# A patch-embedding, attention and mixture-of-experts block: dense transfers moved to ScalarE's queue, sorted blocks alone in SyncE's, dense rounds begun first, and first-layer weights centred instead of block means

## What was changed

Five parts. (1) Spreads of dense weights and stores of dense results are started from ScalarE's queue, a spread as one whole quad (two transfers) instead of four shares of two; SyncE keeps block loads, and reads places for six blocks at a time. (2) Block work in the rounds runs `SKEW` = 4 rounds behind the dense work, so there are four rounds without blocks at the start and four more without dense work at the end. (3) The second batch of dense weights is saved after the first 24 blocks are started, and turned in round 6. (4) The dense choices of the first batch are taken in two steps of the first stage instead of four, one step later. (5) The first-layer weights, times gamma, are multiplied by the centring matrix once in the set-up, and the blocks' means are no longer taken: a block's rows are only scaled.

```diff
 SyncE
-                for c in range(2):
-                    spread_weights(c)
-                save_weights(1)
                 sp.wait_ge(table_loaded, 16)
                 ...
-                AHEAD = 3
-                for k in range(AHEAD):
-                    load_group(k)
-                for c in range(2, SHARES + 1):
-                    spread_weights(c)
-                for r in range(TURNS):
-                    u, e = divmod(r, E)
-                    load_group(r + AHEAD)
-                    if e % 2 == 0 and r // 2 + SHARES + 1 < SHARES * DENSE:
-                        spread_weights(r // 2 + SHARES + 1)
-                    if e == 6 and u > 0:
-                        sp.wait_ge(sum_ready, E * u)
-                        sp.dma_start(out_dense[u - 1, :, :], ...)
+                for first in range(0, NB, READ):          # READ = 6
+                    if first == SLOTS:
+                        for batch in range(1, DENSE_BATCHES):
+                            save_weights(batch)
+                    load_blocks(first, min(first + READ, NB))
 TensorE, set-up
+                def centre_first_layers():
+                    pe.wait_ge(setup_vec, SETUP_GAMMA)
+                    for part in range(2):
+                        some = slice(E // 2 * part, E // 2 * part + E // 2)
+                        last = nc.tensor.matmul(w1_banks[part], center, w1_gamma[:, some, :]..., start=True, stop=True)
+                    last.then_inc(setup_mm, 1)
 TensorE, ScalarE and VectorE, rounds
-                for r in range(TURNS + 4):
+                for r in range(TURNS + SKEW + 4):         # SKEW = 4
+                    k = r - SKEW                          # block work takes k for r
 ScalarE
+                def spread_weights(u):
+                    act.wait_ge(w_saved, 16 * SAVES * (u // BATCH + 1))
+                    wait(act, weighted_ready, E * (u - 1))
+                    for half in range(2):
+                        rows = w_rows[E * half:E * half + E, u, :, :].rearrange("e k n -> e (k n)")
+                        act.dma_start(wb[u % 2][D * half:D * half + D, :, :],
+                                      rows.unsqueeze(0).to_broadcast([D, E, T])).then_inc(wb_loaded[u % 2], 16)
+                def store_dense(u):
+                    act.wait_ge(sum_ready, E * u + E)
+                    act.dma_start(out_dense[u, :, :], result[u % 2][:, :]).then_inc(out_stored[u % 2], 16)
 ...
+                    if r == 0:
+                        spread_weights(0)
+                    if e == 4 and u + 1 < DENSE:
+                        spread_weights(u + 1)
+                    if e == 6 and 0 < u < DENSE:
+                        store_dense(u - 1)
 VectorE
-                def take_stats(b):
-                    nc.vector.bn_stats(stats[b % 2][:, :], block_rows[s][:, 0:D])
-                def take_mean(b):
-                    nc.vector.bn_aggr(mean_var[b % 2][:, :], stats[b % 2][:, :])
-                def norm_block(k, n, b):
+                def scale_block(k, n, b):
                     nc.vector.tensor_scalar(normed[k % 2][:, n, :, :], rows[:, 0:D].unsqueeze(1).to_broadcast([P, 2, D]),
-                                            mean_var[b % 2][:, 0:1], rows[:, RSTD:RSTD + 1], ALU.subtract, ALU.mult)
+                                            rows[:, RSTD:RSTD + 1], None, ALU.mult)
-                for batch in range(DENSE_BATCHES):
-                    turn_weights(batch)
-                blocks_of_round(-1, 0)
+                steps(step, {-1: set_up_attention, NQ + 1: turn_first_weights})
+                    if r == SKEW + 2:
+                        turn_weights(DENSE_BATCHES - 1)
```

More of the change, by code:

```diff
@@ L57, in vit_block_program @@
     SLOTS = 24
+    READ = 6
+    SKEW = 4
     SAVE_START = 6
@@ L120, in vit_block_program @@
         qk_bank, b1_bank, br_bank = banks[3:6]
+        w1_banks = banks[6:8]
         tok_w_loaded, weights_loaded, expert_weights_loaded = (
@@ L235, in vit_block_program @@
         ROUTE_START = BATCH + 1
-        DENSE_START = SPARSE + BATCH + 1
+        DENSE_START = SPARSE + BATCH + 2
         def sorting(t):
@@ L245, in dense_routing @@
             b, phase = divmod(t - DENSE_START, BATCH)
-            return (b, phase) if b >= 0 else (None, -1)
+            return (b, phase) if b >= 0 and phase < 2 else (None, -1)
         EMBED = (range(0, 2), range(2, 3), range(3, 4), range(4, KC))
@@ L275, in vit_block_program @@
         block_pair = [sb(f"block_pair{s}", [P, PAIR_COLS]) for s in range(SLOTS)]
-        stats = [sb(f"stats{s}", [P, 6]) for s in range(2)]
-        mean_var = [sb(f"mean_var{s}", [P, 2]) for s in range(2)]
         normed = [sb(f"normed{s}", [P, GROUP, 2, D]) for s in range(2)]
@@ L292, in vit_block_program @@
         gelu_ready = sem("gelu_ready")
-        SHARES = E // 2
-        wb_loaded = [sem(f"wb_loaded{c}") for c in range(2 * SHARES)]
+        wb_loaded = [sem("wb_loaded0"), sem("wb_loaded1")]
         y_done = sem("y_done")
@@ L300, in vit_block_program @@
         block_stored = [sem(f"block_stored{s}") for s in range(SLOTS)]
-        stats_ready, mean_ready, normed_ready = sem("stats_ready"), sem("mean_ready"), sem("normed_ready")
+        normed_ready = sem("normed_ready")
         normed_T_done, normed_T_ready = sem("normed_T_done"), sem("normed_T_ready")
@@ L396, in save_weights, with load_blocks @@
                                          w_turned[r:r + ROUTES, :, 0:last_n - first_n]).then_inc(w_saved, 16)
[L398 to L414, removed]
+                def load_blocks(first, end):
+                    pieces = block_places[0:1, 2 * first:2 * end].rearrange("o (b k) -> o b k", k=2)
                     rows = places(pieces[:, :, 0], (PAIRS * CAP_BLOCKS + PAIRS - 1) * P * ROW)
                     weights = places(pieces[:, :, 1], PAIRS * P * PAIR_COLS)
-                    for b, row, weight in zip(group(k), rows, weights):
+                    for b, row, weight in zip(range(first, end), rows, weights):
                         s = b % SLOTS
+                        wait(sp, block_stored[s], 16 * (b // SLOTS))
                         sp.dma_start(block_rows[s][:, :], rows_at(row)).then_inc(block_loaded[s], 16)
@@ L422, in load_group @@
                             .then_inc(block_loaded[s], 16)
-                sp.wait_ge(tok_done, NQ)
                 save_weights(0)
-                for c in range(2):
-                    spread_weights(c)
-                save_weights(1)
                 sp.wait_ge(table_loaded, 16)
@@ L432, in _ @@
                 sp.wait_ge(rows_scattered, 16 * SPARSE * PIECES)
-                AHEAD = 3
-                for k in range(AHEAD):
-                    load_group(k)
-                for c in range(2, SHARES + 1):
-                    spread_weights(c)
-                for r in range(TURNS):
-                    u, e = divmod(r, E)
-                    load_group(r + AHEAD)
-                    if e % 2 == 0 and r // 2 + SHARES + 1 < SHARES * DENSE:
-                        spread_weights(r // 2 + SHARES + 1)
-                    if e == 6 and u > 0:
-                        sp.wait_ge(sum_ready, E * u)
-                        sp.dma_start(out_dense[u - 1, :, :], result[(u - 1) % 2][:, :]).then_inc(out_stored[(u - 1) % 2], 16)
+                for first in range(0, NB, READ):
[3 more added lines that the diff above has]
+                    load_blocks(first, min(first + READ, NB))
                 sp.wait_ge(sum_ready, E * DENSE)
@@ L467, in first_biases @@
                         last = nc.tensor.matmul(b1_bank[:, e:e + 1], w1_sb[0:D, e, :], beta[0:D, :], start=True, stop=True)
+                    last.then_inc(setup_mm, 1)
[3 more added lines that the diff above has]
+                        some = slice(E // 2 * part, E // 2 * part + E // 2)
+                        last = nc.tensor.matmul(w1_banks[part], center, w1_gamma[:, some, :].rearrange("p e h -> p (e h)"),
+                                                start=True, stop=True)
                     last.then_inc(setup_mm, 1)
@@ L613, in step @@
                             .then_inc(var1_done, 1)
+                    if late:
+                        centre_first_layers()
                     if att:
@@ L723, in _ @@
                 pe.wait_ge(xc2_ready, NQ)
-                for r in range(TURNS + 4):
-                    if 0 <= r - 3 < TURNS:
-                        pair_second_layers(r - 3)
+                for r in range(TURNS + SKEW + 4):
+                    k = r - SKEW
+                    if 0 <= k - 3 < TURNS:
+                        pair_second_layers(k - 3)
                     if 0 <= r - 2 < TURNS:
                         second_layer(r - 2)
[L729 to L734, removed]
+                    if 0 <= k < TURNS:
+                        turn_blocks(k)
+                    if 0 <= k - 4 < TURNS:
+                        turn_back(k - 4)
+                    if 0 <= k - 1 < TURNS:
```

(74 more changed lines are left out.)

## The computation

```python
h = patches(x) @ tok_W.T + tok_b                 # 128 images, 196 patches each, 768 values to 64
h = concatenate([cls_tok, h], axis=1)            # 197 tokens an image
h = h + attention(layernorm(h), Wq, Wk)          # one head, d = 64, values are the input itself
u = layernorm(h)
mu = mean(u); var = mean((u - mu)**2)            # the ffn normalizes its input once more
xn = (u - mu) * rsqrt(var + eps) * gamma + beta
top_vals, top_idx = top_k(xn @ Wr + br, 2)       # 2 of 8 experts for each token
w = softmax(top_vals)
for e in range(8):                               # hidden width 128
    y += (gelu(xn @ W1[e] + b1[e]) @ W2[e] + b2[e]) * w_full[e]
h = h + y
```

## The kernel as it stood

| what | value |
|---|---|
| median of three runs | 877.74 us |
| the profiled execution, its own time | 876.48 us |
| its span in the profile | 874.7 us |
| TensorE matmuls (PE), busy | 721.4 us, 82% |
| TensorE weight loads (PEld), busy | 437.0 us, 50% |
| VectorE (DVE), busy | 628.9 us, 72% |
| ScalarE (ACT), busy | 538.7 us, 62% |
| GpSimd (POOL), busy | 422.0 us, 48% |
| chain of waits: PE / SyncE's queue (SPq) / DVE | 35% / 31% / 17% |

### Its profile

One profiled execution on the slowest core, in us unless ns is written; L12 is line 12 of the kernel. 1 busy time (PEld: TensorE's weight loads), 2 busy tenths in 40 slices (PEclk: granted clock), 3 DMA queues, 4 the chain that ended last, 5 costly groups with the idle time before them and its releaser, 6 DMA issues.

```text
span 874.7 us, 18632 instructions
## 1 busy us (share of the span) xinstructions
PE 721.4 (82%) x5538; PEld 437.0 (50%) x5538; DVE 628.9 (72%) x1983; ACT 538.7 (62%) x1654; POOL 422.0 (48%) x474
## 2 busy tenths in 40 slices
PE   5999999999999999999987506888877777877882
PEld 2456565656565656565544303554544444544551
DVE  1566787877787878778888524777777777877873
ACT  1476766665757666658676404767676666667671
POOL 0200000665757665757576700455455554555564
PEclk9899999999999999999999656999999999989996
DMA  9549764856465636354512126556655555665530
GB/s 354 221 188 191 221 228 135 254 151 221 156 235 179 237 128 231 131 201 161 210 40 48 35 63 160 151 149 166 151 149 151 151 144 149 160 153 155 132 99 26
DMA packets 98536, 141.48 MB, mean 162 GB/s; under 512 B 52340, under 2 KB 88309, under 8 KB 94453
## 3 DMA queue, kind: packets, MB, share of 16 engines
q1 hardware_dynamic: 86661, 129.30, 49.0%
q0 software_dynamic: 11776, 11.00, 4.3%
HBM read 123.60 MB, written 18.55 MB: 163 GB/s over the span
## 4 chain that ended last, share of the span: by engine, by line
PE 35%; SPq 31%; DVE 17%; issue 8%; ACT 6%; DMA 2%; POOL 0%; POOLq 0%; DVEq 0%; ACTq 0%
PE psum L488 10%; SPq L372 9%; SPq L420 8%; SPq L419 8%; PE psum L527 5%; SPq L405 5%; PE psum L513 5%; PE psum L622 3%; PE psum L501 2%; DVE nmax L1177 2%; ACT probs L778 2%; PE psum L556 2%; PE psum L558 2%; PE psum L637 2%; DVE xc L1281 1%
## 5 line engine op out<-in xcount | busy, mean ns | idle before, releaser
L1436 POOL DMA_INDIRECT out_sorted<-sorted_result,block_rows x176 | 173.3, 984 | 185.3 <-DVE sorted_result L1316 154.5
L1411 POOL DMA_INDIRECT sorted_rows<-rows_all,row_at x192 | 197.3, 1028 | 61.2 <-issue 59.3
L488 PE MATMUL psum<-xt,tok_w_sb 128*64 128x392 f32 x768 | 156.3, 518 | 6.7 <-DMA xt<-x_in 6.7
L879 ACT ACTIVATE pair_gelu<-psum,block_pair 128x128 f32<-128x128 f32 x352 | 97.7, 374 | 48.2 <-PE psum L697 44.3
L1423 POOL TENSOR_TENSOR h_store<-hidden_hi,hidden_lo 128x394 f32<-128x394 f32 x32 | 32.8, 1026 | 180.5 <-DVE hidden_lo L1275 135.8
L769 ACT ACTIVATE probs<-psum,nmax 99x197 f32<-99x197 f32 x256 | 107.2, 430 | 9.3 <-DVE nmax L1177 9.2
L685 PE MATMUL psum<-mats_sb,normed 128*128 128x128 f32 x176 | 34.0, 300 | 94.4 <-DVE normed L1333 94.3
L1177 DVE TENSOR_REDUCE nmax<-psum 99x2 f32<-99x394 f32 x128 | 69.0, 559 | 29.0 <-PE psum L501 28.4
L1323 DVE BATCH_NORM_STATS2 stats<-block_rows 128x6 f32<-128x64 f32 x176 | 39.0, 221 | 67.4 <-DMA block_pair<-pair_weights 66.2
L685 PEld LDWEIGHTS psum<-mats_sb,normed 128*128 128x128 f32 x176 | 19.1, 147 | 136.6 <-issue 136.6
L513 PEld LDWEIGHTS psum<-mats_sb,probs 99*99 99x99 f32 x512 | 52.9, 169 | 57.8 <-ACT probs L778 37.2
(11 more groups left out here) (184 smaller groups left out, 1625.9 us busy)
## 6 DMA issues: line engine op xcount, KB each, us to landing
xt<-x_in SPq DMA_DIRECT2D x31, 2352.0 KB, 9.2
block_pair<-pair_weights SPq DMA_DIRECT2D x176, 129.5 KB, 2.2
wb<-w_rows SPq DMA_DIRECT2D x64, 197.0 KB, 3.6
block_rows<-sorted_rows SPq DMA_DIRECT2D x176, 34.0 KB, 2.0
sorted_rows<-rows_all,row_at POOLq DMA_INDIRECT x192
out_sorted<-sorted_result,block_rows POOLq DMA_INDIRECT x176, 2.7
xt<-x_in SPq DMA_DIRECT2D x3, 784.0 KB, 6.3
out_dense<-result SPq DMA_DIRECT2D x8, 197.0 KB, 3.6
```

Source lines behind the costliest of these rows:

```text
L488: last = nc.tensor.matmul(tok_bank[D * half:D * half + D, 0:2 * PATCHES], tok_w_sb[:, c, :], xt[p][:, c, half, :], start=(c == 0), stop=(c ...
L879: last = nc.scalar.activation(pair_gelu[k % 2][:, n, h, :], bank[:, n, :], ACT.Gelu, bias=bias[:, 2 * P + h:2 * P + h + 1])
L1411: nc.gpsimd.indirect_dma_start(sorted_rows, bass.IndirectOffsetOnAxis(row_at[:, u // BATCH, r:r + 1], 0), rows_all[:, u, m, :], None).then ...
L1436: nc.gpsimd.indirect_dma_start(out_sorted, bass.IndirectOffsetOnAxis(block_rows[s][:, ID:ID + 1].bitcast(u32), 0), sorted_result[s][:, :], ...
```

## Timing with the edit

Run time went down by 6.0%.

The kernel after takes 824.28 us (median of four runs, 822.84 to 830.46) against 879.51 us for the kernel before, measured beside it: 0.940 of the time before, 95% interval 0.936 to 0.944. The profiled execution took 822.9 us, with a span of 821.0 us.

A forecast was written before the change was run, and what follows sets the result against it. It took PE, 4.06 us a round, as what is left, with rounds of 4.25 us: first joint round at 525 us, 60 joint rounds 255 us, last eight 33 us, sum 813 us; 796 to 842 in eight cases of ten.

The forecast's parts named there:

- SyncE's queue sets the round of 5.09 us: Second-stage rounds before: reads and starts take SyncE's queue 4.50 us for three blocks, plus 1.2 us a spread every second round.
- VectorE's statistics weren't the limit: Second-stage rounds: VectorE loses statistics and means, over 0.6 us a round by the first, but wasn't the limit.
- Places for six blocks at once make it about 7.5 us for six, 3.4 us a round: SyncE's queue after, rid of spreads and dense stores and reading six places at once: 7.5 us for six, 3.4 a round.
- What is left is TensorE, 4.06 us a round, so rounds of 4.25 us: Joint rounds after: PE at 4.06 us remains, GpSimd's scatters need 3.2 us, so a round is expected to take 4.25 us.
- the way to the other side: Whole-quad spreads collide with block loads, rounds stay 5.1 us, tail grows 9 us: 885 us or more; slower given 0.02.
- The first joint round, with dense and block work, at 525 us, with four dense rounds filling the wait: Seam: block loads start earlier, four dense rounds fill the wait, the first spread delays the first weighing; joint rounds from 525 us.
- 33 us for the block-only rounds at the end: Last eight rounds: 22 scatters at 1.16 us and some 7 us for pipeline and last landing, 33 us.

## Review

### Why the prediction was right, and where its sum was off

The change made the kernel 55 us faster (824.28 for 879.51 us) because SyncE's queue, which starts the transfers one after another, no longer carries the dense spreads and stores. Before, the queue took longer to start a round's transfers than any engine took to work on them: from 560 to 780 us it waited for nothing, and the loads of the 176 blocks stretched over 320.9 us. In the kernel after they take 282.4 us, and with this one part alone, the spreads still in small shares but started by ScalarE, they take 283.6 us and the kernel 838.8 us. The second cause is order: the saves of the second batch and the first spreads no longer stand ahead of the first block, which is loaded 14.0 us after the last attention result and not 27.2.

What the prediction said, step by step:

- *SyncE's queue sets the round of 5.09 us.* Right. Moving spreads and stores off it shortened the rounds to 4.50 us by itself. Its own prices, 4.50 us for three blocks and 1.2 us for a spread every second round, come to 4.7 us a round only; it didn't say what the other 0.4 us were. That it is the starting of transfers and not only their sharing a queue showed when spreads stayed in SyncE's queue as whole quads, the same bytes in 48 fewer starts: 15 us came off (863.3 us). The Trainium skill, "DMA: Bandwidth & Descriptors", section "Issuing engines are not separate DMA queues", says that starting transfers from several engines saves only the sequencer's time to initiate them, "which is usually small relative to the DMA itself". The first half agrees with these runs, where the bytes still collide. By the second the move would have brought little; here each start is small beside its load (0.33 us for 2.2 us), but SyncE's starts, two in each 1.0 us, stand in one line, and that line was what the kernel waited for.
- *VectorE's statistics weren't the limit.* Right for the kernel before: leaving them and the means out of it changed nothing (881.4 us, ratio 0.999 to 1.007). Putting them back into the kernel after cost 6 us, inside the uncertainty of the two.
- *Places for six blocks at once make it about 7.5 us for six, 3.4 us a round.* This is a term that was mis-sized. Even a group of six without a slow start took 8.5 us, 3.9 us a round, and over the whole stream six blocks took 9.7 us, 4.4 us a round. The prediction took the read of places to cost the same whatever its length; it took 0.66 us for three registers before and 1.26 us for six after, so about 0.21 us for each register, and reading more at once saves nothing. The Trainium skill, "Runtime: NRT & Kernel Launch", section "Instruction fetch mechanics", gives about 200 ns a register for register loads even in bulk; the trace agrees, and with that price for twelve registers the prediction's working would have come to about 8.8 us for six, an estimate.
- *What is left is TensorE, 4.06 us a round, so rounds of 4.25 us.* Measured 4.40 us from 560 to 780 us, close in size, but TensorE wasn't what was left alone. It was busy 193.1/50 = 3.9 us a round, while SyncE's queue paused for 7.6 of these 220 us only, and over the whole stream its loads came 4.4 us a round. No run made that queue lighter still, so how far below 4.4 us TensorE would have gone isn't shown. The other part is the collision of whole-quad spreads with loads and stores, which the prediction named as the way to the other side and gave no share in the sum. In this stretch TensorE stood still for 26.5 us, six times, once after each spread, while loads or stores that took 2 to 3 us before took 7 to 10. With the spreads cut into shares again the kernel took 816.0 us; the waits became short, but not less in sum, and the granted clock rose from 0.93 to 0.98. The Trainium skill, "DMA: Bandwidth & Descriptors", section "Queues, rings and completion order", says that a DMA engine takes turns between the queues that have work for it, packet by packet; no run here shows these turns, but the late loads beside a spread from another queue fit it.
- *The first joint round, with dense and block work, at 525 us, with four dense rounds filling the wait.* The time was right: the first blocks were turned at 523.8 us. The reason was half wrong. The dense rounds ahead fill the wait, but they bring nothing: with one of them instead of four the kernel took 824.0 us. What counts at the seam is when the first load starts.
- *33 us for the block-only rounds at the end.* Another mis-sized term: 38.6 us, from the last dense gelu at 782.4 us to 821.0. The prediction took GpSimd's scatters as the limit there. But SyncE started its last load only at 791.2 us, so the tail waited for loads first, like the rounds.

The sum beside the trace: the first joint round at 523.8 us and not 525, joint rounds 258.6 us and not 255, the end 38.6 us and not 33. That is 821.0 us of span and not 813; the device time of that execution is 1.9 us above its span, and the median of the runs 1.4 us above it again. That the forecast came within 11 us of the 824.3 measured was in part luck: 4.25 us a round was worked out for TensorE, and the queue, priced at 3.4 us and put aside, came to 4.4.

### What to carry to other kernels

When transfers are many and small, price the queue that starts them like an engine: starts and register reads per round, one after another, against the busiest engine's work per round. If it is the longest, lightening an engine may bring nothing (here 1.003 without the means), while moving starts to another engine's queue brought 40 of the 55 us. Then price the queue again, from the whole stream and not from its quickest group: here it still ran almost without a pause. Fewer and bigger transfers also save starts, but here a burst of 1.6 MB held up small loads beside it, from the same queue or another; small shares on ScalarE's queue were the best of both, 816.0 us.

### What the hardware showed that wasn't expected

- Reading block places into registers costs by the register: 1.26 us for six, 0.66 us for three.
- While a spread of two 788 KB transfers was landing (a median of 9.4 us), some loads of 130 KB, which had taken 2.2 us, and some stores of results, took 7 to 10 us, whether they shared its queue or not.
- TensorE's busy time in 220 us was 193.1 us with whole spreads and 193.4 us with shares, at granted clocks of 0.93 and 0.98. After one stall of 5.3 us the clock was 0.54 for the next 6 us, with 38 matmuls where the 6 us after that had 58: a long stall cost more than its own length.
- Eight of 276 load starts on SyncE's queue took 1.1 to 1.6 us and not 0.33. No run here tells why.
